# Evicting a unit's transposed probabilities in one instruction instead of two

## The chip, the cores and the metric

The kernel runs on one core of one Trainium2 chip. The metric is the device time of one execution in microseconds (us). The kernel before has a median of 1290.2 us over three runs (1289.42 to 1291.03).

## The reference, cut to what matters

Two cross-attention layers read the same short context (4 batches, 77 rows, 512 wide); the sequence has 4 batches of 2048 rows, 512 wide; 16 heads of 32.

```python
# layer 0, added to x
xn, fn = layernorm(x), layernorm(ctx)
q, k, v = heads(xn @ Wq), heads(fn @ Wk), heads(fn @ Wv)
x = x + concat(softmax(q @ k.T / sqrt(32)) @ v)
# layer 1, on the result
Q, K, V = heads(x @ Wq.T + bq), heads(ctx @ Wk.T + bk), heads(ctx @ Wv.T + bv)
x = layernorm(concat(softmax(Q @ K.T / sqrt(32)) @ V) @ Wo.T + bo + x)
```

## The kernel before, in words

The 8192 rows are cut into 16 blocks of 512 rows (4 tiles of 128). A **unit** is one tile with 8 of the 16 heads in one layer: 8 units per block and layer, 256 in all. A unit's scores are 128 rows by 8 heads by 77 keys, 616 columns, padded to 640, which are 5 chunks of 128. To keep accuracy, each operand of a matmul is split into a high and a low part, and three products are summed.

The life of a unit: TensorE makes its scores (L725, two PSUM banks); VectorE finds each head's maximum (`find_top`, L1109) and subtracts it (`subtract_top`, L1117) into `prob` in SBUF; ScalarE takes the exponential in place (`exponent`, L902); TensorE transposes the five chunks into the PSUM tensor `turned` (`turn_prob`, L735), which has two banks of 512 f32 columns; ScalarE copies them as f16 into the high part (`prob_high`, L907); VectorE subtracts that from `turned` for the low part (`prob_low`, L1124); TensorE weighs the values (`weigh_values`, L753, 15 matmuls, three to a chunk) into `heads_out`, whose last column of each head is the softmax denominator; VectorE inverts it (`invert`, L1132) and scales the heads (`norm_heads`, L1146).

Before the change, chunks 0 to 2 lie in the first bank (384 columns) and chunks 3 and 4 in the second (256), and `prob_high` and `prob_low` each run twice per unit. The semaphores `s_turned`, `s_phigh` and `s_plow` count two to a unit.

The order on each engine is written out by hand and software-pipelined. A **round** m has 16 **steps**, (layer, u) for layer 0 and 1 and u from 0 to 7; rounds 2 to 13 run in a hardware loop on every engine, the others are unrolled. In the step of unit n:

- TensorE: transpose the probabilities of n, weigh the values of n-1, make the scores of n+2, then the step's "misc" items.
- ScalarE: the high part of the last step's second item, `prob_high` of n, the exponential of n+1, then the first item's high part, layer norms and copies of keys and values.
- VectorE: `find_top` of n+1, low part of the last step's first item, `subtract_top` of n+1, low part of its second item, `prob_low` of n first part, `invert` of n-1, `prob_low` of n second part, in half of the steps a `bn_stats`, `norm_heads` of n-1, and where there was a `bn_stats` its `bn_aggr`.

The misc items are given by the table `plan`: projections (`qa`, `qb`: 12 matmuls of 512 columns, L597; `wo`: the same, L705) and transposes of a tile (`xT`, `cT`, `zT`: 4 of 128 columns, L691). Most steps hold one projection. Steps (0,7) and (1,0) hold two `zT` each and (1,6) and (1,7) three `xT`, and these have no projection. An item's bank is free, and its result is usable, when VectorE has taken its low part (L1080, L1086, L1089). `norm_heads` waits for `s_rden` (its own `invert`) and for the place that it writes. In the loop the values of waits are computed from the round's register, and a wait can stand as an instruction of its own in the engine's queue (DVEq).

Of the kernel before, what the change touches and what calls it, by code (L numbers as in the profile page):

```python
# [27 lines left out]
ACT = mybir.ActivationFunctionType  # L28
AX = mybir.AxisListType

P = 128
HI, LO = 0, 1
# [26 lines left out]
def build(nc, x, ctx_in, ctxT_in, wq0, wk0, wv0, gx, bx, gf, bf, w1T, bq1, bk1, bv1, woT, bo, lng, lnb, out):  # L59
# [13 lines left out]
    CH = -(-UK // P)  # L73
    UP = CH * P
# [8 lines left out]
    for j in range(CH):  # L83
        a, b = P * j // C, min(-(-min(P * (j + 1), UK) // C), UK // C)
# [97 lines left out]
    def unit(layer, b, u):  # L182

        if layer == 0:
            return u + 1 if isinstance(b, int) and b == 0 else b * (2 * UNITS) + (u + 1 - UNITS)
        return b * (2 * UNITS) + (u + 1 + (UNITS if isinstance(b, int) and b == BLOCKS - 1 else 2 * UNITS))
# [12 lines left out]
    with ctx:  # L199
        def sb(name, shape, dt=F32):  # L200
            return ctx.enter_context(nc.sbuf_tensor(name, shape, dt))
# [7 lines left out]
        turned = ctx.enter_context(nc.psum_tensor("turned", [P, 2, 512], F32))  # L209
        heads_out = ctx.enter_context(nc.psum_tensor("heads_out", [P, 512], F32))  # L210
        misc = ctx.enter_context(nc.psum_tensor("misc", [P, 512], F32))

        ident = sb("ident", [P, P])
        ones = sb("ones", [P, P])

# [23 lines left out]
        prob = [prob_all[:, i * UP:(i + 1) * UP] for i in range(2)]  # L239
        probT = [[sb(f"probT{i}{s}", [P, UP], F16) for s in range(2)] for i in range(2)]  # L240
# [27 lines left out]
        s_turned = sem("prob_turned")  # L268
        s_phigh = sem("prob_high")
        s_plow = sem("prob_low")  # L270
# [332 lines left out]
        def _(pe):  # L603
            pe.wait_ge(s_id, 2)
            for q, l in enumerate(LAYERS):
# [7 lines left out]
                if q == 0:  # L613

                    pe.wait_ge(s_cz, B)
                    for k in range(KC):
                        for b in range(B):
                            mm = pe.transpose(value_bank(k)[:, b * C:(b + 1) * C], zc[0:C, b, k * P:(k + 1) * P],
                                              ident[0:C, 0:C])
# [3 lines left out]
                for b in range(B):  # L623
# [4 lines left out]
                    n = 0  # L628
# [24 lines left out]
            def do_misc(m, layer, u, place, midway=lambda: None):  # L653

                item = item_at(m, layer, u, place)
                if item is None or item[0] in turned_from:
                    midway()
                if item is None:
                    return
                kind, t, b = item  # L660
                bank = bank_of(kind, t, b)
                if place == 1:
                    last, unit_before = last_in_bank(m, layer, u)
                    if last:
                        pe.wait_ge(s_low, MISC.done(*last))
                    elif unit_before:
                        pe.wait_ge(s_plow, 2 * unit(*unit_before))
                    elif isinstance(m, int) and m == -1:
                        pe.wait_ge(s_vfull, 2 * B)
                elif unit_at(m, layer, u + 1):  # L670
                    pe.wait_ge(s_sub, unit(*unit_at(m, layer, u + 1)))
                elif a_item_before(*step_before(m, layer, u)):
                    pe.wait_ge(s_low, MISC.done(*a_item_before(*step_before(m, layer, u))))

                made_from = {("qa", 0): ("zT", 3), ("qb", 0): ("xT", 3)}
                if kind == "wo":
                    pe.wait_ge(s_low, MISC.done("cT", t, b))
                elif kind == "qa" and isinstance(b, int) and b == 0 and t == 0:
                    pe.wait_ge(s_wlow, 5)
                if (kind, t) in made_from:  # L680
                    pe.wait_ge(s_low, MISC.done(*made_from[kind, t], b))
                if kind in turned_from:
                    src = turned_from[kind]
                    if kind == "zT":
                        pe.wait_ge(s_z[t], b * 16 + 16)
                    elif kind == "xT":
                        pe.wait_ge(s_x1, b * TILES + (t + 1))
                    else:
                        pe.wait_ge(s_norm, unit(1, b, 2 * t + 1))
                    for k in range(KC):  # L690
                        mm = pe.transpose(bank[:, k * P:(k + 1) * P], src[:, t, k * P:(k + 1) * P], ident[:])  # L691
                elif kind in projections:
                    if isinstance(b, int) and b == 0 and t == 0 and kind == "qb":
                        pe.wait_ge(s_wlow, 6)
                    w, act = projections[kind]
                    mm = project(pe, bank, w, act, t, midway)
                else:
                    if isinstance(b, int) and b == 0 and t == 0:
                        pe.wait_ge(s_wlow, 7)
                    n = 0  # L700
                    for k in range(KC):
                        if k == KC // 2:
                            midway()
                        for i, j in ((HI, HI), (HI, LO), (LO, HI)):
                            mm = pe.matmul(bank, cT[i][:, k, t * P:(t + 1) * P], w_o[j][:, k, :],  # L705
                                           start=(n == 0), stop=(n == 3 * KC - 1))
                            n += 1
                mm.then_inc(s_misc, 1)
# [20 lines left out]
            def turn_prob(layer, b, u):  # L729
                n = unit(layer, b, u)  # L730
                pe.wait_ge(s_exp, n)
                if not is_int(n, 1):
                    pe.wait_ge(s_plow, 2 * n - 2)
                for c in range(CH):
                    mm = pe.transpose(turned[:, c // 3, c % 3 * P:(c % 3 + 1) * P],  # L735
                                      prob[u % 2][:, c * P:(c + 1) * P], ident[:])
                    if c in (2, CH - 1):
                        mm.then_inc(s_turned, 1)

            def weigh_values(layer, b, u):  # L740
                n = unit(layer, b, u)
                if not is_int(n, 1):
                    pe.wait_ge(s_norm, n - 1)
                if u == 0:
                    pe.wait_ge(s_kv[layer], b * RENEWALS + RENEWALS)
                half, y = u % 2, heads_out
                pt = probT

                for c, (h0, h1, s) in enumerate(spans):
                    if c in (0, 3):  # L750
                        pe.wait_ge(s_plow, 2 * n - (1 if c == 0 else 0))
                    for i, j in ((HI, HI), (HI, LO), (LO, HI)):
                        mm = pe.matmul(y[:, h0 * VW:h1 * VW], pt[i][u % 2][:, c * P:(c + 1) * P],  # L753
                                       vnow(layer, j, half, s, h1 - h0),
                                       start=(c == 0 and i == HI and j == HI),
                                       stop=(c == CH - 1 and i == LO), skip_group_check=True)
                mm.then_inc(s_pv, 1)
# [35 lines left out]
        def _(act):  # L793
# [108 lines left out]
                act.activation(p, p, ACT.Exp).then_inc(s_exp, 1)  # L902

            def prob_high(layer, b, u):
                for part, (a, z) in enumerate(((0, 3 * P), (3 * P, UP))):
                    act.wait_ge(s_turned, 2 * unit(layer, b, u) - 1 + part)
                    act.activation(probT[HI][u % 2][:, a:z], turned[:, part, 0:z - a], ACT.Copy).then_inc(s_phigh, 1)  # L907

            def round_(m):
                for layer in range(2):  # L910
# [51 lines left out]
        def _(dve):  # L962
# [148 lines left out]
            def subtract_top(layer, b, u):  # L1111
                n = unit(layer, b, u)
                s, mx = seen_scores(u)
                dve.wait_ge(s_top, n)
                if not is_int(n, 2):
                    dve.wait_ge(s_turned, 2 * n - 4)
                dve.tensor_tensor(prob[u % 2][:, 0:UK].rearrange("p (g h c) -> p g h c", g=2, c=C), s,  # L1117
                                  mx.unsqueeze(3).to_broadcast([P, 2, GH, C]),
                                  ALU.subtract).then_inc(s_sub, 1)

            def prob_low(layer, b, u, part):
                a, z = ((0, 3 * P), (3 * P, UP))[part]
                dve.wait_ge(s_phigh, 2 * unit(layer, b, u) - 1 + part)
                dve.tensor_tensor(probT[LO][u % 2][:, a:z], turned[:, part, 0:z - a], probT[HI][u % 2][:, a:z],  # L1124
                                  ALU.subtract).then_inc(s_plow, 1)

            y = heads_out[:, 0:8 * VW].rearrange("p (h v) -> p h v", v=VW)
# [47 lines left out]
            def round_(m):  # L1175
                for layer in range(2):
                    for u in range(UNITS):
# [5 lines left out]
                            subtract_top(*ahead)  # L1183
                        take_low(item_at(*step_before(m, layer, u), 1))
                        if now:
                            prob_low(*now, 0)
                        if last:
                            invert(*last)
                        if now:
                            prob_low(*now, 1)  # L1190
                        stats = stats_at(m, layer, u)
                        if stats:
                            first_part, second_part, b, t = stats
# [67 lines left out]
```

## Time and profile before

| | |
|---|---|
| median of three runs | 1290.2 us |
| span of the profiled execution | 1289.3 us |
| TensorE busy | 1191.2 us, 92% |
| VectorE busy | 1083.5 us, 84% |
| ScalarE busy | 788.4 us, 61% |
| GpSimd busy | 481.4 us, 37% |
| mean granted TensorE clock | 0.985 |

The span reaches from the first to the last instruction of the profiled execution. It lies 0.9 us below the median of the runs; of the profiled execution no other time is given. Busy shares are means over stages with different limits; the groups of rows below are from single stretches.

### The profile page before, as it was taken

How to read it: one execution, taken by the hardware profiler on the slowest of the kernel's cores; microseconds unless marked ns; L12 is line 12 of the kernel's file. 1: busy time of each engine (PE TensorE's matmuls, PEld its weight loads, DVE VectorE, ACT ScalarE, POOL GpSimd, SP SyncE). 2: the span in 40 equal slices, each digit the busy share in tenths (PEclk: the TensorE clock that was granted, in tenths of full speed). 3: DMA queues.
4: the chain of work that ended last, by engine and by line, in shares of the span. 5: the costliest groups of instructions: out<-in, count | busy, mean ns of one | idle time of the engine just before them, and what ended most of it. 6: DMA issues, size and time to landing. Idle time of an engine off the chain costs nothing.

```text
span 1289.3 us, 29725 instructions
## 1 busy us (share of the span) xinstructions
PE 1191.2 (92%) x9968; PEld 983.4 (76%) x9968; DVE 1083.5 (84%) x2371; ACT 788.4 (61%) x1407; POOL 481.4 (37%) x783
## 2 busy tenths in 40 slices
PE   5877899999999999999999999999999999999796
PEld 4656688787787878788787888788787878788674
DVE  5757888888888888888888888888888888888875
ACT  3345665757566666667566666766666666665542
POOL 5202313525262433526252433525252342515242
PEclk9979999999999999999999999999999999999998
DMA  6343010202011020202011020202011020100001
GB/s 211 70 92 125 22 53 18 83 9 81 16 50 39 24 73 16 81 8 73 24 41 49 24 73 8 89 8 73 16 41 56 16 81 9 59 9 26 9 17 42
DMA packets 53620, 61.88 MB, mean 48 GB/s; under 512 B 24085, under 2 KB 24597, under 8 KB 53577
## 3 DMA queue, kind: packets, MB, share of 16 engines
q1 hardware_dynamic: 53577, 61.31, 15.0%
q8 instruction: 27, 0.44, 0.1%
q14 instruction: 16, 0.13, 0.0%
HBM read 26.44 MB, written 16.78 MB: 34 GB/s over the span
## 4 chain that ended last, share of the span: by engine, by line
PE 68%; DVE 17%; issue 7%; ACT 3%; SPq 2%; DMA 2%; DVEq 0%; POOL 0%; POOLq 0%; ACTq 0%
PE misc L597 27%; PE misc L705 14%; PE scores L725 10%; PE turned L735 7%; PE heads_out L753 6%; DVE xT L1089 4%; DVE probT L1124 3%; DVE top L1109 3%; PE scores L691 3%; SPq L394 2%; DVE prob L1117 2%; ACT q_all L864 1%; DVE x L1146 1%; DMA xin<-xnew 1%; DVE rden L1132 1%
## 5 line engine op out<-in xcount | busy, mean ns | idle before, releaser
L597 PE MATMUL misc<-xT,w_q 128*128 128x512 f32 x1476 | 388.9, 408 | 11.3 <-DVE xT L1089 9.9
L597 PEld LDWEIGHTS misc<-xT,w_q 128*128 128x128 f32 x1476 | 268.7, 189 | 72.7 <-DVE xT L1089 14.7
L725 PE MATMUL scores<-k_now,q_all 128*128 128x308 f16 x1536 | 246.2, 297 | 23.5 <-DVE xT L1089 17.3
L907 ACT ACTIVATE probT<-turned 128x384 f16<-128x384 f32 (+1 forms) x512 | 194.3, 434 | 119.0 <-PE turned L735 118.6
L1124 DVE TENSOR_TENSOR probT<-turned,probT 128x384 f16<-128x384 f32 (+1 forms) x512 | 235.9, 461 | 4.1 <-ACT probT L907 4.0
L902 ACT ACTIVATE prob<-prob 128x616 f32<-128x616 f32 x256 | 184.9, 722 | 51.5 <-DVE prob L1117 51.0
L1117 DVE TENSOR_TENSOR prob<-scores,top 128x616 f32<-128x616 f32 x256 | 203.4, 795 | 12.4
L735 PE MATMUL turned<-ident,prob 128*128 128x128 f32 x1280 | 185.1, 276 | 25.0 <-DVE probT L1124 21.2
L705 PE MATMUL misc<-w_o,cT 128*128 128x512 f32 x756 | 201.8, 410 | 0.1
L1109 DVE TENSOR_REDUCE top<-scores 128x8 f32<-128x616 f32 x256 | 199.8, 781 | 1.2 <-PE scores L725 1.1
L735 PEld LDWEIGHTS turned<-ident,prob 128*128 128x128 f32 x1280 | 151.8, 141 | 60.3 <-DVE probT L1124 17.1
L753 PE MATMUL heads_out<-v_now,probT 128*128 128x66 f16 (+1 forms) x3840 | 184.5, 200 | 3.5 <-DVE zc L1146 2.7
L725 PEld LDWEIGHTS scores<-k_now,q_all 128*128 128x128 f16 x1536 | 132.7, 98 | 70.6 <-DVE xT L1089 20.3
L753 PEld LDWEIGHTS heads_out<-v_now,probT 128*128 128x128 f16 x3840 | 176.5, 98 | 8.5 <-DVE zc L1146 3.8
L864 ACT ACTIVATE q_all<-misc,cols 128x512 f16<-128x512 f32 x123 | 84.6, 688 | 155.9 <-PE misc L597 155.9
L530 POOL TENSOR_TENSOR x1b<-x,rows_bc 128x512 f32<-128x512 f32 x64 | 82.2, 1286 | 216.9 <-DVE zc L1080 216.9
L705 PEld LDWEIGHTS misc<-w_o,cT 128*128 128x128 f32 x756 | 137.4, 190 | 28.2 <-DVE cT L1089 0.5
L475 POOL TENSOR_TENSOR rstd<-mv,eps 128x1 f32<-128x1 f32 (+1 forms) x129 | 25.4, 197 | 353.9 <-DVE mv L1037 262.9
L1086 DVE SCALAR_TENSOR_TENSOR q_all<-misc,cols,q_all 128x512 f16<-128x512 f32 x123 | 92.3, 751 | 69.2 <-ACT q_all L864 65.4
L518 POOL TENSOR_TENSOR x<-x,xin 128x512 f32<-128x512 f32 x64 | 82.1, 1283 | 125.0 <-DVE x L1146 125.0
L539 POOL TENSOR_TENSOR zc<-zc,rows_bc 128x512 f32<-128x512 f32 x61 | 77.7, 1274 | 69.3 <-ACT zc L873 69.3
L866 ACT ACTIVATE cT<-scores 128x512 fp32r<-128x512 f32 x63 | 37.7, 598 | 94.1 <-PE scores L691 94.0
(117 smaller groups left out, 1402.8 us busy)
## 6 DMA issues: line engine op xcount, KB each, us to landing
xnew<-x SPq DMA_DIRECT2D x64, 256.0 KB, 2.7
xin<-xnew SPq DMA_DIRECT2D x64, 256.0 KB, 2.7
result<-zc SPq DMA_DIRECT2D x64, 256.0 KB, 2.0
x1b<-w_turned SPq DMA_DIRECT2D x2, 1024.0 KB, 8.6
x<-w_turned SPq DMA_DIRECT2D x1, 1024.0 KB, 6.7
x<-wk SPq DMA_DIRECT2D x1, 1024.0 KB, 8.2
x1b<-wv SPq DMA_DIRECT2D x1, 1024.0 KB, 5.3
x<-wq SPq DMA_DIRECT2D x1, 1024.0 KB, 5.4
```

What stands on the lines that cost most here:

```text
L597: mm = pe.matmul(dst, w[a][:, k, g * P:(g + 1) * P], act[b][:, k, :], start=(n == 0), stop=(n == 3 * KC - 1))
L705: mm = pe.matmul(bank, cT[i][:, k, t * P:(t + 1) * P], w_o[j][:, k, :], start=(n == 0), stop=(n == 3 * KC - 1))
L725: mm = pe.matmul(scores[:, half, g, 0:GK], q[i][:, 2 * half + g, t * P:(t + 1) * P], k_now[layer][:, j, 2 * half + g, :], start=(r == 0), ...
L735: mm = pe.transpose(turned[:, c // 3, c % 3 * P:(c % 3 + 1) * P], prob[u % 2][:, c * P:(c + 1) * P], ident[:])
L753: mm = pe.matmul(y[:, h0 * VW:h1 * VW], pt[i][u % 2][:, c * P:(c + 1) * P], vnow(layer, j, half, s, h1 - h0), start=(c == 0 and i == HI an ...
L864: act.activation(dst, src, ACT.Identity, bias=cols[:, bias_col[kind], t:t + 1]).then_inc(s_high, 1)
L902: act.activation(p, p, ACT.Exp).then_inc(s_exp, 1)
L907: act.activation(probT[HI][u % 2][:, a:z], turned[:, part, 0:z - a], ACT.Copy).then_inc(s_phigh, 1)
L1086: dve.scalar_tensor_tensor(dst, src, cols[:, bias_col[kind], t:t + 1], high, ALU.add, ALU.subtract).then_inc(s_low, 1)
L1109: dve.tensor_reduce(mx, s, AX.X, ALU.max).then_inc(s_top, 1)
L1117: dve.tensor_tensor(prob[u % 2][:, 0:UK].rearrange("p (g h c) -> p g h c", g=2, c=C), s, mx.unsqueeze(3).to_broadcast([P, 2, GH, C]), ALU. ...
L1124: dve.tensor_tensor(probT[LO][u % 2][:, a:z], turned[:, part, 0:z - a], probT[HI][u % 2][:, a:z], ALU.subtract).then_inc(s_plow, 1)
```

## The change

The five chunks of a unit are put into 640 successive PSUM columns (512 in the first bank, 128 in the second), the high part is one ScalarE instruction over 640 columns, the low part one VectorE instruction over 640 columns, and the three semaphores count one to a unit. On VectorE `invert` comes behind the whole `prob_low`, directly ahead of `norm_heads` or of the step's `bn_stats`. TensorE's `weigh_values` waits for the low part once.

```diff
+        turned_flat = turned[:].rearrange("p a b -> p (a b)")
...
                 if not is_int(n, 1):
-                    pe.wait_ge(s_plow, 2 * n - 2)
+                    pe.wait_ge(s_plow, n - 1)
                 for c in range(CH):
-                    mm = pe.transpose(turned[:, c // 3, c % 3 * P:(c % 3 + 1) * P],
-                                      prob[u % 2][:, c * P:(c + 1) * P], ident[:])
-                    if c in (2, CH - 1):
-                        mm.then_inc(s_turned, 1)
+                    mm = pe.transpose(turned_flat[:, c * P:(c + 1) * P], prob[u % 2][:, c * P:(c + 1) * P], ident[:])
+                mm.then_inc(s_turned, 1)
...
-                    if c in (0, 3):
-                        pe.wait_ge(s_plow, 2 * n - (1 if c == 0 else 0))
+                    if c == 0:
+                        pe.wait_ge(s_plow, n)
...
             def prob_high(layer, b, u):
-                for part, (a, z) in enumerate(((0, 3 * P), (3 * P, UP))):
-                    act.wait_ge(s_turned, 2 * unit(layer, b, u) - 1 + part)
-                    act.activation(probT[HI][u % 2][:, a:z], turned[:, part, 0:z - a], ACT.Copy).then_inc(s_phigh, 1)
+                act.wait_ge(s_turned, unit(layer, b, u))
+                act.activation(probT[HI][u % 2][:], turned_flat[:, 0:UP], ACT.Copy).then_inc(s_phigh, 1)
...
-            def prob_low(layer, b, u, part):
-                a, z = ((0, 3 * P), (3 * P, UP))[part]
-                dve.wait_ge(s_phigh, 2 * unit(layer, b, u) - 1 + part)
-                dve.tensor_tensor(probT[LO][u % 2][:, a:z], turned[:, part, 0:z - a], probT[HI][u % 2][:, a:z],
+            def prob_low(layer, b, u):
+                dve.wait_ge(s_phigh, unit(layer, b, u))
+                dve.tensor_tensor(probT[LO][u % 2][:], turned_flat[:, 0:UP], probT[HI][u % 2][:],
                                   ALU.subtract).then_inc(s_plow, 1)
...
                         if now:
-                            prob_low(*now, 0)
+                            prob_low(*now)
                         if last:
                             invert(*last)
-                        if now:
-                            prob_low(*now, 1)
                         stats = stats_at(m, layer, u)
```

## Rows read from the trace of the kernel before

**Rows 1.** The page, chain that ended last: shares of the span by engine.
```profile
PE 68%; DVE 17%; issue 7%; ACT 3%; SPq 2%; DMA 2%; DVEq 0%; POOL 0%; POOLq 0%; ACTq 0%
```

**Rows 2.** Waits: who waited for whom, total us, times, longest us.
```profile
DVE q_all L1086 <- ACT q_all L864: 76.7, 85, 4.5
...
PE turned L735 <- DVE probT L1124: 21.2, 40, 2.3
...
PE scores L725 <- DVE xT L1089: 17.3, 44, 3.5
...
PEld misc L597 <- DVE xT L1089: 14.7, 17, 2.1
...
DVE probT L1124 <- ACT probT L907: 4.0, 10, 1.1
```

**Rows 3.** Timeline (start, us, what, [idle before <- releaser]), 605 to 614.
```profile
605.26 0.76 ACT L907 ACTIVATE probT<-turned 128x384 f16<-128x384 f32 x2
605.40 0.75 DVE L1086 SCALAR_TENSOR_TENSOR q_all<-misc,cols,q_all 128x512 f16<-128x512 f32 x1 [1.09 <-ACT q_all L864]
...
606.07 0.55 DVE L1124 TENSOR_TENSOR probT<-turned,probT 128x384 f16<-128x384 f32 x1
...
606.53 0.20 DVE L1132 RECIPROCAL rden<-heads_out 128x8 f32<-128x8 f32 x1
606.64 0.37 DVE L1124 TENSOR_TENSOR probT<-turned,probT 128x256 f16<-128x256 f32 x1
606.93 0.41 DVE L1146 TENSOR_TENSOR x<-heads_out,rden 128x256 f32<-128x256 f32 x1
...
607.27 0.80 DVE L1109 TENSOR_REDUCE top<-scores 128x8 f32<-128x616 f32 x1
...
607.99 0.68 DVE L1089 TENSOR_TENSOR xT<-scores,xT 128x512 fp32r<-128x512 f32 x1
...
613.93 3.04 PE L597 MATMUL misc<-xT,w_q 128*128 128x512 f32 x12 [0.43 <-DVE xT L1089]
```

**Rows 4.** Timeline, 642 to 645, around the loop's end.
```profile
642.27 0.20 DVE L1132 RECIPROCAL rden<-heads_out 128x8 f32<-128x8 f32 x1
...
642.67 0.41 DVE L1146 TENSOR_TENSOR zc<-heads_out,rden 128x256 f32<-128x256 f32 x1
...
643.09 0.80 DVE L1109 TENSOR_REDUCE top<-scores 128x8 f32<-128x616 f32 x1
...
643.81 0.68 DVE L1089 TENSOR_TENSOR xT<-scores,xT 128x512 fp32r<-128x512 f32 x1
...
644.54 0.96 PE L725 MATMUL scores<-k_now,q_all 128*128 128x308 f16 x6 [0.42 <-DVE xT L1089]
```

**Rows 5.** Timeline of VectorE: an instruction that waits for the one ahead.
```profile
620.29 0.77 DVE L1109 TENSOR_REDUCE top<-scores 128x8 f32<-128x616 f32 x1
621.19 0.80 DVE L1117 TENSOR_TENSOR prob<-scores,top 128x616 f32<-128x616 f32 x1
...
1268.84 0.21 DVE L1132 RECIPROCAL rden<-heads_out 128x8 f32<-128x8 f32 x1 [1.27 <-PE heads_out L753]
1269.08 0.42 DVE L1146 TENSOR_TENSOR zc<-heads_out,rden 128x256 f32<-128x256 f32 x1
```

**Rows 6.** The chain in order of time (start us, us, what), near the end.
```profile
1208.16 0.34 PE turned L735 x3
...
1208.52 0.50 ACT probT L907
...
1209.04 0.31 DVE probT L1124
```

**Rows 7.** Groups by form: busy us, mean ns of one, idle before.
```profile
L907 ACT ACTIVATE probT<-turned 128x384 f16<-128x384 f32 x256 | 124.2, 485 | 119.0 <-PE turned L735 118.6
L907 ACT ACTIVATE probT<-turned 128x256 f16<-128x256 f32 x256 | 98.0, 383 | 0.0
```

**Rows 8.** Timeline of VectorE in a step with a projection.
```profile
658.26 0.69 DVE L1089 TENSOR_TENSOR cT<-scores,cT 128x512 fp32r<-128x512 f32 x1 [0.55 <-ACT cT L866]
```

More of the change, by code:

```diff
@@ L666, in do_misc @@
                     elif unit_before:
-                        pe.wait_ge(s_plow, 2 * unit(*unit_before))
+                        pe.wait_ge(s_plow, unit(*unit_before))
                     elif isinstance(m, int) and m == -1:
@@ L1115, in subtract_top @@
                 if not is_int(n, 2):
-                    dve.wait_ge(s_turned, 2 * n - 4)
+                    dve.wait_ge(s_turned, n - 2)
                 dve.tensor_tensor(prob[u % 2][:, 0:UK].rearrange("p (g h c) -> p g h c", g=2, c=C), s,
```

## The prediction

> **What bounds the kernel now.** I read the chain first, then the waits, then the timeline of the stretches in which TensorE waits. The chain [rows 1] gives TensorE 68% and VectorE 17%: most of the span is TensorE's, but there are stretches that belong to VectorE. The waits [rows 2] say which. VectorE's own largest wait is for ScalarE's high part of a projection, 76.7 us in 85 waits. That is VectorE with time to spare in steps that hold a projection, since that high part waits for TensorE. The other way round, TensorE waits for VectorE's low parts: `turned` for `prob_low` 21.2 us in 40 waits, scores for `xT` 17.3 us in 44, a projection's weights for `xT` 14.7 us in 17. All of these stand in two short stretches of every round, those whose steps have transposes of tiles in place of a projection.
>
> The timeline shows the first [rows 3], units (0,7), (1,0) and (1,1). At 605.40 VectorE is released by TensorE's last projection; from there until TensorE's next projection at 613.93, which had to wait for the last `xT`, VectorE starts each instruction as soon as the one ahead has streamed through. `find_top` to the next takes 607.99 - 607.27 = 0.72 us for 616 columns. The chain runs through VectorE alone there. The second stretch is units (1,6) and (1,7) and ends at 644.54, when TensorE's scores get the bank of `xT` [rows 4]. Walking the timeline, each stretch occurs 14 times, 12 of them in the loop. In each, two `norm_heads` are in VectorE's packed part, and none of these four steps has a `bn_stats`. So: what the change does to VectorE's order between `prob_low` and `norm_heads`, in those 56 places, goes straight into the end. What it does in steps with a projection is hidden under TensorE.
>
> **VectorE, part by part.** Before, from the first `prob_low` to `norm_heads`: 606.93 - 606.07 = 0.86 us [rows 3]. It splits into 0.46 us for 384 columns (to 606.53), 0.11 for the reciprocal (to 606.64) and 0.29 for 256 columns. The 512 columns of `xT` last 0.68 us and the 256 of `norm_heads` 0.41 [rows 3], so a column takes 1.05 ns; the columns alone are then 0.40 and 0.27 us, and the two instructions cost 0.06 and 0.02 us of spacing beside them. One of 640 columns has 0.67 us of columns. No row shows one. Bounds: with the 0.02 us it is 0.69; with the 0.13 us that the 512 columns of the projection's low part take beyond their 0.54 (606.07 - 605.40 = 0.67) it is 0.80. I take 0.73, with the 0.06 of the 384-column one, near the 0.07 of `find_top` (0.72 for 0.65). `find_top` also reads two banks in one instruction, so I add nothing for crossing into the second bank. The merge thus saves 0.02 us of VectorE's time.
>
> The order costs more. `norm_heads` needs the reciprocal. Before, the second `prob_low` stood between them and covered its latency: norm_heads never waited. Now nothing does. The row without anything between is at the end [rows 5]: reciprocal at 1268.84, `norm_heads` at 1269.08, so 0.24 us, which is its 0.21 and 0.03 of signal. Now: 0.73 + 0.24 = 0.97, against 0.86: about **+0.10 us** (starts are rounded to 0.01). That is outside the loop. In the loop a wait may stand in the queue as its own instruction, and then the gap is larger: `find_top` ends at 621.06, `subtract_top`, which waits for it, starts at 621.19 [rows 5], 0.13 us. With that, 0.20 + 0.13 + 0.73 - 0.86 = 0.20 us, say 0.19 by the same rounding. Both kinds of wait occur for `norm_heads`; I take the middle, **0.145**, for those in the loop.
>
> The last step of a round in the loop is dearer. From the reciprocal's end, 642.47, to `find_top` at 643.09 [rows 4] the queue releases `norm_heads` and then does the loop's jump, 0.62 us in a row; `norm_heads` to `find_top` is 0.42 there against 0.34 elsewhere [rows 3]. The reciprocal begins 0.73 in place of 0.46 us behind `prob_low`'s start, so that jump is late by **0.27 us**, 11 times.
>
> Sum over the stretches: of 56 places 48 lie in the loop, 11 of these at its jump. 37 x 0.145 + 11 x 0.27 + 8 x 0.10 = 5.4 + 3.0 + 0.8 = 9.1 us. With every wait at 0.10, the jump included, it is 5.6; with every one at 0.19 and 640 columns at 0.80, 14.
>
> The Trainium skill ("Perfetto Trace Analysis", Optimizing Scalar/DVE Operations) gives about 125 ns per VectorE instruction on PSUM and says that grouping helps a saturated engine. By that a pair merged would save 0.125 us, and 56 places would come out at 9.1 - 56 x 0.105 = 3 us, an estimate; the rows show 0.06 and 0.02 of spacing beside the columns, and 0.86 - 0.125 would leave less than the columns and the reciprocal's 0.24 need together. The sum goes by the rows.
>
> **ScalarE.** 485 and 383 ns for 384 and 256 columns [rows 7] are 0.8 ns a column, so 640 take 0.69 us in place of 0.76 for the pair [rows 3]. Bounds: 0.76 if two banks cost what two instructions do, 0.58 if all that the second has beside its columns (0.383 - 0.205) goes. But VectorE can now start only when all of it is done, and ScalarE only when all five transposes are. At the stretch's entry: 605.26 + 0.69 + 0.03 = 605.98, before VectorE is free at 606.07, so it fits by 0.09 us; at 0.76 still by 0.02. Inside the stretches `prob_high` ends over 0.5 us before `prob_low`, as VectorE is behind.
>
> In steps with `wo` ScalarE waits for the transposes themselves: two more, 0.22 us by 0.11 each, and 0.69 against 0.49 for the first part make `prob_low` about 0.41 us late. Here VectorE has idle time further on, 0.55 us at the least that I found [rows 8], and TensorE needs that low part only a whole projection later. Nothing is lost. Where there is no such cover, near both ends, the chain itself runs transposes, `prob_high`, `prob_low` [rows 6]: 1208.16 to 1209.04. That pattern stands on the chain 4 times (three at the end, one at the start); each costs 0.41 less 0.03 saved later, 0.38: 1.5 us. Another 9 `norm_heads` of the unrolled ends lie on VectorE's chain: 0.9 us.
>
> **TensorE.** The low part is whole earlier: before, the second part starts 0.57 us after the first and takes 0.37, ending at 0.94; now 0.73 + 0.08 = 0.82 us. So `turned` of the next unit starts 0.13 us earlier where it waits. In the stretches that buys nothing, as TensorE then stands at the next wait for `xT` [rows 3, 4]; at some 3 places of the ends it gives 0.4 us back. One wait and one signal fewer per unit among 15 and 5 matmuls cost nothing before, since the matmuls follow without gaps.
>
> **Sum.** 9.1 + 1.5 + 0.9 - 0.4 = 11.1 us on the profiled execution's span of 1289.3. The runs' median is 0.9 us above that span; with it 1290.2 + 11.1 = **1301.3 us**.
>
> **Rivals.** *Earlier transposes free TensorE (faster).* If the start of `turned` decided the stretches, its 40 waits [rows 2] would shrink by 0.13 us each, 5.2 us, and the norms' delay would fall into VectorE's slack: 1290.2 - 5.2 + 1.5 = 1286.5. It decides from the point where a stretch ends at `turned` and not at `xT`. For it: this wait is TensorE's largest for VectorE. Against: 44 waits of the scores and 17 of the projections for `xT` come after it. 9%.
>
> *The stretches absorb it (no change).* If the packed part has hidden play, only the ends pay: 1290.2 + 2.0 = 1292.2. Against: the starts follow column counts to a few hundredths. 7%.
>
> *Latency everywhere (much slower).* If the 0.41 us of the late low part reached TensorE in the steps with `wo` as well, some four a round, 56 in all: 56 x 0.38 = 21 us on top, 1322. The Trainium skill (the same section) says that breaking up instructions may allow work to be completed sooner where an engine that isn't saturated makes bubbles on others, which is what the two parts did. For it: `prob_low` waited for `prob_high` 10 times, 4.0 us [rows 2]. Against: the idle time of rows 8. 4%.
>
> **How the numbers follow.** Forecast 80%. About 0.2%, 2.6 us, is what a measurement can tell from no change. Slower 84% (forecast and the last rival), same 7%, faster 9%. The forecast's own range is 5.6 + 1.5 to 14 + 2.4 with some for the entry, so 1297 to 1307; I leave out a little at the top and reach down toward the second rival: 1295 to 1306.
>
> **What would show it.** One `prob_low` of about 0.82 us with the reciprocal 0.73 us after its start; `norm_heads` 0.24 to 0.33 us behind the reciprocal in steps without `bn_stats`, with a new row of waits `norm_heads` on the reciprocal; `find_top` at the loop's jump about 0.27 us later; the two stretches longer by 0.3 and 0.4 us a round, and steps with a projection unchanged. A stretch that doesn't lengthen, or a projection step that does, makes the prediction wrong.

## The result and the profile after

The changed kernel takes 1301.3 us (median of four runs, 1300.4 to 1303.8) against 1289.9 us before on the same chip: 1.0086 times as long, 95% interval 1.0071 to 1.0100. That is 11.4 us more; 11.1 were forecast. Run again beside the kernel before it gave 1.0095 (1.0078 to 1.0112). The profiled execution has a span of 1301.9 us, 12.6 more than the span of before; it is the slowest of the four.

The groups by form of the changed kernel (busy us, mean ns of one, idle before) answer to [rows 7]:

```profile
L905 ACT ACTIVATE probT<-turned 128x640 f16<-128x640 f32 x256 | 179.0, 699 | 138.0 <-PE turned L736 137.7
L1121 DVE TENSOR_TENSOR probT<-turned,probT 128x640 f16<-128x640 f32 x256 | 209.3, 817 | 24.1 <-ACT probT L905 22.7
```

Both evictions cost what was worked out: 0.70 us (0.69 forecast) and 0.82 us (0.82). ScalarE is busy for less than before (775.8 us). The time must have gone elsewhere. The waits, total us, times, longest, answer to [rows 2]:

```profile
DVE q_all L1084 <- ACT q_all L863: 76.5, 85, 4.0
...
PE scores L726 <- DVE xT L1087: 24.4, 46, 3.5
...
DVE probT L1121 <- ACT probT L905: 22.7, 38, 1.4
...
PE turned L736 <- DVE probT L1121: 12.7, 35, 0.7
```

VectorE's spare time in steps with a projection (first line) is as before. TensorE waits 8.5 us less for the low part at `turned`, as it is whole earlier (in the first stretch 1.49 us behind the start of the projection's low part, 1.61 before), and 7.1 us more for `xT` at the scores: the next wait has taken over, as one expects where VectorE is the bound. VectorE now waits 22.7 us for `prob_high` (4.0 before), and that has to be looked at. One sign that the prediction named is missing: no row of waits has `norm_heads` behind the reciprocal. That gap is seen in the timeline alone.

The timeline of the first stretch (start, us, what, [idle before <- releaser]) answers to [rows 3]:

```profile
609.32 0.75 DVE L1084 SCALAR_TENSOR_TENSOR q_all<-misc,cols,q_all 128x512 f16<-128x512 f32 x1 [0.99 <-ACT q_all L863]
...
609.99 0.82 DVE L1121 TENSOR_TENSOR probT<-turned,probT 128x640 f16<-128x640 f32 x1
...
610.72 0.20 DVE L1129 RECIPROCAL rden<-heads_out 128x8 f32<-128x8 f32 x1
...
611.04 0.42 DVE L1143 TENSOR_TENSOR x<-heads_out,rden 128x256 f32<-128x256 f32 x1
...
613.99 0.81 DVE L1121 TENSOR_TENSOR probT<-turned,probT 128x640 f16<-128x640 f32 x1
...
614.72 0.20 DVE L1129 RECIPROCAL rden<-heads_out 128x8 f32<-128x8 f32 x1
...
614.96 0.42 DVE L1143 TENSOR_TENSOR x<-heads_out,rden 128x256 f32<-128x256 f32 x1
...
618.13 1.17 PE L598 MATMUL misc<-xT,w_q 128*128 128x512 f32 x4 [0.43 <-DVE xT L1087]
```

The reciprocal starts 0.73 us behind the low part. `norm_heads` starts 0.32 us behind the reciprocal in the first unit and 0.24 us in the second; before, nothing waited. The chain (start us, us, what) shows the difference: in the first unit an instruction of VectorE's queue (DVEq), the wait, stands between the two by itself; in the second none does, as the wait is part of `norm_heads`.

```profile
610.81 0.12 DVE rden L1129
...
610.96 0.04 DVEq L1137
...
611.04 0.07 DVE x L1143
...
614.81 0.13 DVE rden L1129
614.93 0.02 issue
614.96 0.05 DVE x L1143
```

The stretch from the projection's low part to TensorE's next projection is 618.13 - 609.32 = 8.81 us, against 613.93 - 605.40 = 8.53 us before: 0.28 longer. At the second stretch, around the loop's jump [rows 4]:

```profile
646.87 0.20 DVE L1129 RECIPROCAL rden<-heads_out 128x8 f32<-128x8 f32 x1
...
647.19 0.42 DVE L1143 TENSOR_TENSOR zc<-heads_out,rden 128x256 f32<-128x256 f32 x1
...
647.68 0.80 DVE L1107 TENSOR_REDUCE top<-scores 128x8 f32<-128x616 f32 x1
```

`norm_heads` to `find_top` is 0.49 us here against 0.42 before. Set side by side by the starts of each unit's first transpose, every round in the loop loses 0.26 to 0.31 us in the first stretch and 0.35 to 0.36 in the second (0.30 in the loop's last round, which doesn't jump back); the unrolled rounds lose 0.20 and 0.21. All the steps between gain or lose under 0.01 us. Over both stretches of 14 rounds this is 8.6 us. The start adds 0.9 us, and the end 3.8, of which 1.6 are a dip of the clock that the last section tells of; the first transposes came 0.6 us earlier than in the profile of before. Together 12.6.

### The profile page after: what moved, and what is told of

Read it like the earlier page. It is cut to its first block, busy times and chain, and to the rows that moved or that the text cites. A ratio compares the mean times of both kernels' runs of the same rounds, so it can differ in the third digit from the quotient of the medians.

```text
span 1301.9 us, 28841 instructions
## 1 busy us (share of the span) xinstructions
PE 1197.0 (92%) x9968; PEld 983.9 (76%) x9968; DVE 1089.5 (84%) x2115; ACT 775.8 (60%) x1151; POOL 481.7 (37%) x783
## 4 chain that ended last, share of the span: by engine, by line
PE 68%; DVE 18%; issue 6%; ACT 4%; SPq 2%; DMA 1%; DVEq 0%; POOL 0%; POOLq 0%; ACTq 0%
PE misc L598 26%; PE misc L706 14%; PE scores L726 10%; PE turned L736 7%; PE heads_out L752 6%; DVE probT L1121 4%; DVE top L1107 4%; DVE xT L1087 4%; PE scores L692 3%; SPq L395 2%; DVE prob L1115 2%; ACT q_all L863 2%; DVE q_all L1084 2%; DVE rden L1129 1%; PE turned L598 1%
## 5 line engine op out<-in xcount | busy, mean ns | idle before, releaser
L905 ACT ACTIVATE probT<-turned 128x640 f16<-128x640 f32 x256 | 179.0, 699 | 138.0 <-PE turned L736 137.7
L1121 DVE TENSOR_TENSOR probT<-turned,probT 128x640 f16<-128x640 f32 x256 | 209.3, 817 | 24.1 <-ACT probT L905 22.7
L752 PEld LDWEIGHTS heads_out<-v_now,probT 128*128 128x128 f16 x3840 | 173.8, 97 | 13.2 <-DVE zc L1143 5.2
L893 ACT ACTIVATE k_now<-k_all 32x616 f16 (+1 forms) x128 | 91.9, 718 | 2.3
```

The source lines that it names most:

```text
L905: act.activation(probT[HI][u % 2][:], turned_flat[:, 0:UP], ACT.Copy).then_inc(s_phigh, 1)
L1121: dve.tensor_tensor(probT[LO][u % 2][:], turned_flat[:, 0:UP], probT[HI][u % 2][:], ALU.subtract).then_inc(s_plow, 1)
```

## The experiments

The order theory: the loss is the reciprocal's latency, which the second half of the low part used to cover. Its rivals: the latency of whole evictions, and instructions over two banks that are dearer in themselves. Times are medians; ratios are against the kernel before on the same chip, with 95% intervals.

**The reciprocal ahead of the merged low part.**

```diff
-                        if now:
-                            prob_low(*now)
                         if last:
                             invert(*last)
+                        if now:
+                            prob_low(*now)
```

> The changed kernel with one swap on VectorE: the reciprocal stands ahead of the merged low part instead of behind it, so that the low part covers its latency again; both evictions stay one instruction of 640 columns. Order theory (the loss is the reciprocal's uncovered latency ahead of the scaling of the heads): low part's start to scaling falls from 0.96 to 1.07 us back to 0.74, with 0.115 for the reciprocal ahead of it 0.85 against 0.86 before; the two stretches of a round lose their 0.29 and 0.36 us and the jump at the loop's end no longer waits (11 x 0.09 saved); near the ends the late eviction still costs some 1 us. About 1289 us, 1287.5 to 1291. Latency rival (the loss is that ScalarE waits for five transposes and VectorE for 640 columns): nothing returns, 1299 to 1302. Width rival (an instruction over two banks is itself dearer): nothing returns either.

Measured: 1288.5 us, ratio 0.9979 (0.9967 to 0.9992). All of the loss is gone and a little more, with both evictions merged as in the change: the latency rival and the width rival fall. The timeline of VectorE in its first stretch:

```profile
602.77 0.20 DVE L1129 RECIPROCAL rden<-heads_out 128x8 f32<-128x8 f32 x1
602.89 0.77 DVE L1121 TENSOR_TENSOR probT<-turned,probT 128x640 f16<-128x640 f32 x1
603.58 0.41 DVE L1143 TENSOR_TENSOR x<-heads_out,rden 128x256 f32<-128x256 f32 x1
603.99 0.80 DVE L1107 TENSOR_REDUCE top<-scores 128x8 f32<-128x616 f32 x1
...
606.60 0.20 DVE L1129 RECIPROCAL rden<-heads_out 128x8 f32<-128x8 f32 x1
606.72 0.77 DVE L1121 TENSOR_TENSOR probT<-turned,probT 128x640 f16<-128x640 f32 x1
607.41 0.41 DVE L1143 TENSOR_TENSOR x<-heads_out,rden 128x256 f32<-128x256 f32 x1
607.74 0.79 DVE L1107 TENSOR_REDUCE top<-scores 128x8 f32<-128x616 f32 x1
```

Reciprocal to `norm_heads` is 0.81 us for both instructions, where 0.86 stood before [rows 3]; I had expected 0.85. Of the first unit's gain nothing arrives: `find_top` follows 0.41 us behind `norm_heads` there and 0.33 in the second unit. The first of these two `find_top` starts 2.80 us behind the unit's first transpose in both kernels, and in both right behind the matmuls of its scores, which end at 603.95 here and at 607.24 in the kernel before (its `find_top`: 607.27 [rows 3]):

```profile
602.99 0.96 PE L726 MATMUL scores<-k_now,q_all 128*128 128x308 f16 x6
```
```profile
606.28 0.96 PE L725 MATMUL scores<-k_now,q_all 128*128 128x308 f16 x6
```

So a delay in that place costs, and a gain gives nothing. A round in the loop gains 0.06 us in the first stretch and 0.23 in the second, where the loop's jump no longer waits either; an unrolled round gains 0.12 to 0.14 us in each.

**The kernel before, with the reciprocal behind both parts.**

```diff
                         if now:
                             prob_low(*now, 0)
-                        if last:
-                            invert(*last)
-                        if now:
                             prob_low(*now, 1)
+                        if last:
+                            invert(*last)
```

> The kernel before with one swap on VectorE: the reciprocal stands behind the second part of the low part, directly ahead of the scaling of the heads; both evictions stay two instructions, first part after three transposes. Order theory: first part's start to scaling 0.46 + 0.29 + 0.24 = 0.99 us where the wait stands in the instruction, 1.08 where it stands alone, the loop's jump 0.29 later: some 0.7 us a round, 10.5 us with the ends, 1300.5 us (1298 to 1303). Latency rival and width rival: the kernel before, 1290 us within 1.

Measured: 1303.9 us, ratio 1.0114 (1.0098 to 1.0131). The order alone, nothing merged, makes the loss, and more of it than the change: 3.4 us above the 1300.5 expected, and beyond the upper end of its range. The timeline shows why:

```profile
609.78 0.88 DVE L1124 TENSOR_TENSOR probT<-turned,probT 128x384 f16<-128x384 f32 x2
610.58 0.20 DVE L1132 RECIPROCAL rden<-heads_out 128x8 f32<-128x8 f32 x1
610.89 0.42 DVE L1146 TENSOR_TENSOR x<-heads_out,rden 128x256 f32<-128x256 f32 x1
```

The two parts take 0.80 us to the reciprocal, where the change takes 0.73: with the same order the merge gives 0.06 to 0.07 us back per unit. The stretches are 0.40 and 0.50 us longer than before, 0.11 and 0.14 more than the change's, two such units each.

**ScalarE merged, VectorE as before.** 640 successive columns, one `prob_high`, `prob_low` in two parts with the reciprocal between. Against the kernel before, cut:

```diff
-                for part, (a, z) in enumerate(((0, 3 * P), (3 * P, UP))):
-                    act.wait_ge(s_turned, 2 * unit(layer, b, u) - 1 + part)
-                    act.activation(probT[HI][u % 2][:, a:z], turned[:, part, 0:z - a], ACT.Copy).then_inc(s_phigh, 1)
+                act.wait_ge(s_turned, unit(layer, b, u))
+                act.activation(probT[HI][u % 2][:], turned_flat[:, 0:UP], ACT.Copy).then_inc(s_phigh, 1)
...
             def prob_low(layer, b, u, part):
                 a, z = ((0, 3 * P), (3 * P, UP))[part]
-                dve.wait_ge(s_phigh, 2 * unit(layer, b, u) - 1 + part)
-                dve.tensor_tensor(probT[LO][u % 2][:, a:z], turned[:, part, 0:z - a], probT[HI][u % 2][:, a:z],
+                if part == 0:
+                    dve.wait_ge(s_phigh, unit(layer, b, u))
+                dve.tensor_tensor(probT[LO][u % 2][:, a:z], turned_flat[:, a:z], probT[HI][u % 2][:, a:z],
                                   ALU.subtract).then_inc(s_plow, 1)
```

> Half of the change: 640 successive columns and one ScalarE instruction after five transposes, but VectorE takes the low part in two instructions with the reciprocal between them, as before. Order theory: stretches as before (0.86 us from first part to scaling), only the four places near the ends where transposes, high part and low part follow each other on the chain are later, by about 0.4 us each: 1291.5 us (1290 to 1293). Latency rival: about all of the loss, 1299 to 1302.

Measured: 1292.4 us, ratio 1.0019 (1.0010 to 1.0027). This kernel has the later `prob_high` and not the order, and its waits show that the later `prob_high` is really there:

```profile
DVE probT L1123 <- ACT probT L905: 23.0, 38, 1.9
```

The same 38 waits and 23 us as in the changed kernel, and yet both stretches are as before within 0.03 us and the steps between within 0.01. What it costs stands near the ends, in the chain as forecast (start us, us, what), and answers to [rows 6]:

```profile
1209.64 0.56 PE turned L736 x5
...
1210.23 0.71 ACT probT L905
...
1210.96 0.04 DVE probT L1123
```

Transposes to low part is 1.32 us in place of 0.88: 0.44 late. The end is 1.3 us longer by the unit starts, three times 0.43. In its profile the start is 1.9 us longer too, with a mean granted clock of 0.80 between 125 and 150 us (0.93 before); how much of that is the change stays open.

**The kernel before, with the reciprocal ahead of both parts.**

```diff
-                        if now:
-                            prob_low(*now, 0)
                         if last:
                             invert(*last)
                         if now:
+                            prob_low(*now, 0)
                             prob_low(*now, 1)
```

> The kernel before with the reciprocal ahead of the first part of the low part; both evictions stay two instructions. Order theory: the same VectorE time in the stretches, 0.115 + 0.46 + 0.29 us, and the jump at the loop's end is released earlier (11 x 0.09 us): 1289 us, 1288 to 1290.5; against the merged kernel with the same order it shows what the merge alone is worth, 56 x 0.02 us less near 1 us at the ends, so the two within 1 us. If merging saved 0.125 us per unit in the stretches, the merged one would be 6 us faster than this.

Measured: 1291.6 us, ratio 1.0012 (1.0002 to 1.0021). Expected was a little faster than before; it is a little slower. In the stretches it does what was forecast: the first unchanged, the second 0.10 us shorter at the jump, 1.2 us in all. It loses near the ends, where the reciprocal now makes the low part wait for TensorE's values:

```profile
1207.23 0.56 PE heads_out L753 x15
...
1207.82 0.07 DVE rden L1132
...
1207.95 0.84 DVE probT L1124 x2
```

That is 0.7 us by the unit starts. In its profile the start is 1.5 us longer too, with the same 0.80 of granted clock between 125 and 150 us as in the experiment above, some 10 us at half clock in place of 3.4; what of the ratio is that, and what of it chance, stays open. Against the merged kernel with the same order (0.9979) it is 0.33% slower. So merging is worth some 4 us once the order is right, more than the 1 us expected: 2.8 us in the two profiles' stretches (4.0 less 1.2), the rest outside them. That is far from the 0.125 us a unit that would have made 6 us in the stretches alone.

**The wait for the reciprocal last.** Of the 0.29 and 0.36 us in the loop only 0.20 and 0.21 appear in the unrolled rounds. Is the rest the queue, which stands still at a wait of its own?

```diff
-                dve.wait_ge(s_rden, unit(layer, b, u))
                 to = (x1, zc)[layer][:, t, half * (D // 2):(half + 1) * (D // 2)]
...
                         dve.wait_ge(s_stored[t], 16 * b)
+                dve.wait_ge(s_rden, unit(layer, b, u))
```

> The changed kernel with the waits of the scaling of the heads in another order: the wait for the reciprocal comes last, so that it can stand in the instruction and the wait for the place to write (long fulfilled) stands alone ahead of it. Queue theory (of the 0.29 and 0.36 us a round in the loop, 0.09 us in the first stretch and 0.16 us in the second are not the reciprocal's latency but the queue, which stands still at a wait of its own and takes up the next computed waits and the loop's jump only then): the scaling starts 0.23 us behind the reciprocal in every step without statistics, the stretches lose 0.20 and 0.20 us in the loop as in the unrolled rounds, 12 x 0.09 + 11 x 0.16 = 2.8 us less than the changed kernel, ratio to before about 1.0065. Rival (the wait's place is indifferent, the gap comes from the engine or from the loop itself): 0.32 us stays and the ratio is that of the changed kernel, 1.0085.

Measured: 1304.5 us, ratio 1.0117 (1.0101 to 1.0132), the wrong way. The edit did the opposite of what I meant: the last wait written became the one that stands alone, now in every step, unrolled ones too (the second view is the chain, between the two).

```profile
614.95 0.20 DVE L1129 RECIPROCAL rden<-heads_out 128x8 f32<-128x8 f32 x1
615.25 0.42 DVE L1143 TENSOR_TENSOR x<-heads_out,rden 128x256 f32<-128x256 f32 x1
```
```profile
615.19 0.02 DVEq L1142
```

0.30 us from the reciprocal in the second unit, where the change has 0.24; the unrolled rounds now lose 0.33 to 0.36 us in either stretch, the loop 0.33 and 0.42. As a dose of the same thing it speaks for the queue.

**The changed kernel again**, in that run:

> The changed kernel itself once more, so that the others stand beside it on one chip: ratio to before 1.008 to 1.0095, stretches longer by 0.29 and 0.36 us in the loop and by 0.20 and 0.21 in the unrolled rounds. If a stretch of half granted clock near the end, seen in the first profile, belongs to the change, it is seen again; if it is chance of the execution, it need not be.

Measured: 1302.3 us, ratio 1.0095 (1.0078 to 1.0112); the stretches by 0.27 to 0.31 and 0.34 to 0.37 us longer, 0.20 to 0.22 unrolled. The half clock near the end was not there.

**The wait for the place taken earlier.**

```diff
             def invert(layer, b, u):
 
+                t = u // 2
+                if layer == 0 and exists(b - 1):
+                    dve.wait_ge(s_x1b, (b - 1) * TILES + (t + 1))
...
                 dve.wait_ge(s_pv, unit(layer, b, u))
                 dve.reciprocal(rden[:, u % 2, :], y[:, :, HD]).then_inc(s_rden, 1)
...
                 dve.wait_ge(s_rden, unit(layer, b, u))
                 to = (x1, zc)[layer][:, t, half * (D // 2):(half + 1) * (D // 2)]
-                if layer == 0 and exists(b - 1):
-                    dve.wait_ge(s_x1b, (b - 1) * TILES + (t + 1))
...
```

> The changed kernel with the wait for the place to write taken ahead of the reciprocal, so that the scaling of the heads has one wait, for the reciprocal, which can then stand in the instruction. (With the two waits in another order, in the run before, the reciprocal's wait stood alone in every step, 0.30 us from reciprocal to scaling, and the stretches grew to 0.33 and 0.42 us.) Queue theory: 0.23 us from reciprocal to scaling in every step without statistics; the queue runs on to the next computed waits and the loop's jump while the reciprocal is under way; in the loop the stretches lose 0.20 and 0.20 us a round in place of 0.29 and 0.36: 2.8 us less than the changed kernel, ratio to before 1.006 to 1.0075. Rival (gap and jump don't hang on where the wait stands): 0.29 and 0.36 us remain, ratio 1.0085 to 1.0095.

Measured: 1299.2 us, ratio 1.0075 (1.0062 to 1.0088). The interval overlaps that of the changed kernel, so the time alone doesn't tell them apart; the stretches do, with 6.1 us in all against 8.6. The first stretch loses 0.19 us in the loop as outside, the second 0.26: the queue's part is shown, all of it in the first stretch and 0.10 of the 0.16 us in the second. At the jump:

```profile
645.19 0.19 DVE L1137 RECIPROCAL rden<-heads_out 128x8 f32<-128x8 f32 x1
645.42 0.42 DVE L1144 TENSOR_TENSOR zc<-heads_out,rden 128x256 f32<-128x256 f32 x1
645.91 0.80 DVE L1107 TENSOR_REDUCE top<-scores 128x8 f32<-128x616 f32 x1
```

The gap from the reciprocal is 0.23 us now, but `norm_heads` to `find_top` is still 0.49, 0.06 us more than before. The chain at the jump, in the kernel before and then in this one, shows why:

```profile
642.62 0.04 DVEq L1211
...
642.67 0.07 DVE zc L1146
...
642.98 0.06 DVEq L1211
...
643.09 0.09 DVE top L1109
```
```profile
645.42 0.05 DVE zc L1144
...
645.51 0.06 DVEq L1207
...
645.80 0.06 DVEq L1207
...
645.91 0.09 DVE top L1107
```

The jump (DVEq, L1211 and L1207) takes no longer: its last row stands 0.11 us ahead of `find_top` in both. It starts later. Before, the queue had begun it 0.05 us ahead of `norm_heads`; here it begins only when `norm_heads`, which now holds the wait for the reciprocal itself, has started, and its last row comes 0.38 us behind that in place of 0.31. So the 0.06 us are the reciprocal's latency too: the queue also stands still at a wait that is part of an instruction.

**The merged kernel with the reciprocal first, again.**

> The merged kernel with the reciprocal ahead of the low part, a second time, to see whether it beats the kernel before: first time 0.9979 [0.9967, 0.9992]. Order theory with what the first run's trace shows (0.064 us saved per unit by the merge, 0.06 us a round in the first stretch and 0.23 in the second, the ends 0.4 us longer): 12 x 0.29 + 2 x 0.26 - 0.4 = 3.6 us less, ratio 0.9965 to 0.9985. Rival (the first was chance of the execution): 0.999 to 1.001.

Measured: 1286.6 us, ratio 0.9976 (0.9966 to 0.9987), as the first time. The profile again gains 0.06 and 0.23 us a round. This version beats both kernels: 0.24% less than before, about 1.1% less than the change.

## Why the prediction was right

**What bounds the kernel.** That 56 places between `prob_low` and `norm_heads` carry the result, and nothing else in the body of the run, is shown: the change and every experiment move the two stretches and leave the steps between alone.

**VectorE's order.** 0.10 us per place outside the loop was forecast, 0.145 as a mean in the loop, 0.27 at the jump. Measured: 0.10 where the wait stands in the instruction, 0.18 where it stands alone (0.73 + 0.32 less the 0.87 of before), and 0.26 for what the jump's unit adds to the second stretch (0.36 less 0.10). The sum over the stretches was 9.1 us and is 8.6; I had taken half of the waits in the loop as standing alone, and outside the jump it is one in three.

**What the merge saves: two terms were mis-sized and cancel.** "The merge thus saves 0.02 us of VectorE's time" is wrong. Two parts take 0.80 us to the reciprocal, one instruction 0.73: 0.06 to 0.07. The order then costs more than I took from it, 0.16 us a place (0.80 + 0.23 - 0.87) in place of 0.12. The net 0.10 came out right since I worked out the new sequence as a whole, and its two terms, 0.73 and 0.24, held. The cause of the error: I read the 0.02 us of spacing behind the 256-column part [rows 3] as that part's. It belongs to what follows: behind `prob_low` a reciprocal comes 0.06 us after the last column, a `norm_heads` only 0.02, in the merged form too (0.73 and 0.69 us). The Trainium skill's 125 ns per VectorE instruction on PSUM ("Perfetto Trace Analysis", Optimizing Scalar/DVE Operations) is about twice what a merged pair gave here, 0.06 to 0.07 us; its direction, that grouping helps where the engine is saturated, the first experiment beside the fourth, which has the same order, confirms.

**ScalarE and the late low part.** 0.69 and 0.82 us were right, the cover in steps with a projection too: the merged `prob_high` alone leaves them where they were. Near the ends it came 0.44 us late in the chain, 0.41 forecast. The Trainium skill's advice (the same section), to break up instructions that make bubbles on other engines, finds its case here only there. The ends as a whole were forecast at 2.0 us and measured, without the clock's dip, at 0.9 + 2.2 = 3.1, in the second profile of the same kernel at 0.9 + 1.6 = 2.5.

**TensorE.** `turned` starts earlier and TensorE meets `xT` instead, as forecast: 8.5 us less at the one, 7.1 more at the other. The rival that this would free TensorE fails on that line, and the one of latency everywhere on the third experiment.

**The runs' time and the span.** I put the runs at 0.9 us above the profiled span, from the median. Each later run lists both. The time is 2.1 to 2.3 us above the span in every kernel with two `prob_high` per unit, and 1.7 to 1.9 in every kernel with one. So the profiled execution of before was one of the slower ones (its span of 1289.3 stands against a median of 1287.8 in 55 later runs), and 0.4 us of what the change gives back lies outside the span. No term had that, and no run says where it goes.

That the forecast meets the time to a tenth is luck. The stretches came out 0.5 us below the forecast, the ends 0.5 to 1.1 above it, and 0.4 came back outside the span. The top of the range was also summed too low: 56 x (0.19 + 0.07) is 14.6 and not 14. The mechanism was the forecast one.

## What to carry to other kernels

When two instructions become one, look at what stood between them: here a 0.2 us reciprocal had its latency covered by the second half, and the merge was a loss of 0.86% with it behind and a gain of 0.24% with it ahead. Put a short producer ahead of a long independent instruction and its consumer behind that, and where waits are computed in a loop give the consumer one wait only, since one that stands alone made the consumer 0.09 us later here (0.32 against 0.23) and held up what the queue does next. A delay in a packed stretch arrives in full, while a gain goes only as far as the next thing that is waited for.

## What was not expected of the hardware

The spacing between two VectorE instructions, beyond the columns of the first, went with the second: 0.06 us in front of a reciprocal or a low part, 0.02 in front of `norm_heads`, with the same instruction ahead. What in the second one makes it is not shown.

Stretches in which TensorE was granted the lower of its two levels, 1.2 in place of 2.4 GHz, came at other places from one execution to the next, and near the end that costs. The profile of the changed kernel (in each stretch busy us and count by engine, then the granted share of TensorE's clock) has such a stretch in the second window, where the mean of 0.79 makes 3.4 of 8 us at the lower level:

```profile
1205.00:1227.00 22.00, 16.62 (x180) 13.45 (x177) 20.16 (x40) 12.35 (x19) 4.66 (x8) 1.00 0.01 2
1227.00:1235.00 8.00, 6.57 (x40) 5.35 (x41) 3.61 (x7) 2.11 (x4) 1.64 (x2) 0.79 0.09 33
```

The same place in the second profile of the same kernel:

```profile
1224.00:1232.00 8.00, 5.10 (x41) 4.05 (x39) 5.27 (x10) 3.60 (x7) 3.11 (x3) 1.00 0.09 33
```

The step there lost 1.70 us, and 0.13 in the second profile, where the clock stayed at its upper level. The profiles of the two kernels with the waits in another order show it too (1.8 us lost in that step, and 1.0 in the one before it, where the change loses 0.2), the others don't. TensorE was busy for 16.6 of the 22 us in front of it; in the second profile, without the dip, for 15.9 of 19. Whether the change makes it more frequent stays open.
